# Recommendation tower on one core: gathers by units of 32 rows, z split straight from PSUM, W1 split during the first steps

## The edit

- Gathers fill `emb` by step: six gathers (three units of 32 row slots, two halves) for each of the 16 steps, and `turn_step` is twelve 32x32 matmuls, each on its own 32 partitions. The number of gathers stays 96.
- Masks are made for two picks at once: 13 instructions of 128x1024 in place of 26.
- `raw_mid` lies in the room of `bd`, two buffers, so the loads of two middle tables go out at once, and W1's loads wait only for the split of the small tables. The third middle table is loaded behind W1.
- W1 is split after steps 0, 1, 2 and 3 (3, 3, 3 and 4 blocks), where it was steps 3 to 7.
- Chunk 0 is split too. For chunks 0 to 2, `take(k)` splits each step's `gram` straight from PSUM: ScalarE writes both halves of `z_hi`, VectorE subtracts for `z_lo`. `split_z` is gone.
- `gram`, `z`, `z_hi` and `z_lo` have the samples innermost (`c s` for `s c`): a multiply writes neighbouring columns 16 floats apart, and a weight load of `top1` reads samples side by side.
- `EARLY` is 1 to 12. The last groups [3] and [4, 5] become [3, 4, 5]. The tables of stages are written anew.

The diff's core:

```diff
-EARLY = range(1, 11)
+EARLY = range(1, 13)
-GROUPED = [[0], [1], [2], [3], [4, 5]]
-SPLIT = [1, 2]
+GROUPED = [[0], [1], [2], [3, 4, 5]]
+SPLIT = [0, 1, 2]
-        z_hi = sb("z_hi", [P, P, K1], f32r)
+        z_hi = sb("z_hi", [P, 2, K1, P], f32r)
 def pairs_at(k, b, part):
-            v = gram[part:part + QUAD, k % 2, b // 2, b % 2 * GROUPS * K1:(b % 2 + 1) * GROUPS * K1]
-            return v.rearrange("p (o c) -> p o c", c=K1)
+            v = gram_at(k, b // 2)[part:part + QUAD, :].rearrange("p (c s) -> p s c", c=K1)
+            return v[:, b % 2 * GROUPS:(b % 2 + 1) * GROUPS, :]
 # SP's queue
-            for m in range(1, MIDS):
-                sp.dma_start(raw_mid(m), mids_in[:, m, :, :]).then_inc(mids_here[m], 16)
-            sp.wait_ge(mid_lo_ready, 3 * MIDS)
             for i, part in enumerate(PIECES):
                 sp.dma_start(w1[:, part, :], w1_in[:, part, :]).then_inc(w1_here[i], 16)
+            sp.wait_ge(mid_lo_ready, 3)
+            sp.dma_start(raw_mid(2), mids_in[:, 2, :, :]).then_inc(mids_here[2], 16)
 # turn_step
-                for j, at in parts:
-                    pe.wait_ge(gathered[j], 16 * GROUPS)
-                    chosen = const[:, C_ID + at:C_ID + at + STEP_ROWS]
-                    mm = nc.tensor.matmul(tr[:, 0:STEP_ROWS], emb[:, j, :], chosen, ...)
+                pe.wait_ge(gathered[k], 16 * PER_STEP_GATHERS)
+                for u in range(UNITS):
+                    for q in range(SIDES):
+                        own = slice(QUAD * q, QUAD * (q + 1))
+                        mm = nc.tensor.matmul(tr[own, QUAD * u:QUAD * (u + 1)], emb[own, k, u, :],
+                                              const[own, C_ID + QUAD * q:C_ID + QUAD * (q + 1)], start=True, stop=True)
 # the order on TensorE
-            middle = {7: [(turn, 0)], 11: [(turn, 1)], 13: [(top1, 2, 12)], 14: [(top1, 3, 10)]}
+            middle = {8: [(turn, 0)], 12: [(turn, 1)], 13: [(top1, 2, 5, 8)], 14: [(turn, 2), (turn_y, 1), (top1, 3, 0, 2)],
+                      15: [(turn, 3), (top1, 4), (top2, 2)]}
+            after = {3: [(top1, 0, 0, 2)], 4: [(top1, 0, 2, 6)], 5: [(top1, 0, 6, 9)], 6: [(top1, 0, 9, 12)],
+                     7: [(top1, 0, 12)], 8: [(top1, 1, 0, 3)], 9: [(top2, 0), (top1, 1, 3, 6)], 10: [(top1, 1, 6, 9)],
+                     11: [(turn_y, 0), (top1, 1, 9)], 12: [(top1, 2, 0, 3), (top2, 1), (top1, 2, 3, 5)],
+                     13: [(top1, 2, 8)], 14: [(top1, 3, 2)],
+                     15: [(turn, 4), (start_with_bias,), (top1, 5), (turn_y, 2), (turn, 5), (top2, 3), (turn_y, 3)]}
 # ScalarE, in place of the copy of z's first half and of split_z
+            def take(k):
+                act.wait_ge(gram_half, k + 1)
+                if k not in SPLIT_STEPS:
+                    nc.scalar.copy(z_at(k, 0), pairs_of(k, 0)).then_inc(z_a, 1)
+                    return
+                if k == CHUNKS[SPLIT[2]][0]:
+                    act.wait_ge(h1_ready, 1)
+                nc.scalar.copy(split_at(z_hi, k, 0), pairs_of(k, 0)).then_inc(z_hi_ready, 1)
+                act.wait_ge(gram_ready, k + 1)
+                nc.scalar.copy(split_at(z_hi, k, 1), pairs_of(k, 1)).then_inc(z_hi_ready, 1)
+            after = {0: [(split_w1, 0, 1, 2)], 1: [(split_w1, 3, 4, 5)], 2: [(split_w1, 6, 7, 8)],
+                     3: [(split_w1, 9, 10, 11, 12)], 7: [(copy_h1, 0)], 11: [(copy_h1, 1)], 13: [(copy_h1, 2)],
+                     14: [(copy_h1, 3)], 15: [(copy_h1, 5)]}
 # VectorE, the split form of take, and its masks
+                for half in range(2):
+                    dve.wait_ge(z_hi_ready, before + half + 1)
+                    rest_of_z = nc.vector.tensor_tensor(split_at(z_lo, k, half), pairs_of(k, half),
+                                                        split_at(z_hi, k, half).bitcast(fp32), ALU.subtract)
+                rest_of_z.then_inc(z_b, 1)
-            def mask(g):
-                dve.wait_ge(picked, g + 1)
+            def mask(pair):
+                g = 2 * pair
+                dve.wait_ge(picked, g + 2)
```

More of the change, by code:

```diff
@@ L53 @@
 STEP_ROWS = STEP * GATHERED
[L54 to L62, removed]
-EARLY = range(1, 11)
+UNITS = STEP_ROWS // QUAD
+SIDES = P // QUAD
+HALVES = GROUPS // SIDES
+assert STEP_ROWS % QUAD == 0 and HALVES == 2
+PER_STEP_GATHERS = UNITS * HALVES
+GATHERS = STEPS * PER_STEP_GATHERS
+EARLY = range(1, 13)
 H1, H2 = 512, 256
@@ L459, in top1 @@
                             pe.wait_ge(w1_lo_ready, part.stop)
-                    nc.tensor.matmul(h1p[:, :], z_lo[:, :, k], w1_hi[:, k, :], start=k == 0, stop=False)
-                    nc.tensor.matmul(h1p[:, :], z_hi[:, :, k], w1_lo[:, k, :], start=False, stop=False)
-                    mm = nc.tensor.matmul(h1p[:, :], z_hi[:, :, k], w1_hi[:, k, :], start=False, stop=k == K1 - 1)
+                    of_hi, of_lo = [part[:, SPLIT.index(c) % 2, k, :] for part in (z_hi, z_lo)]
+                    nc.tensor.matmul(h1p[:, :], of_lo, w1_hi[:, k, :], start=k == 0, stop=False)
+                    nc.tensor.matmul(h1p[:, :], of_hi, w1_lo[:, k, :], start=False, stop=False)
+                    mm = nc.tensor.matmul(h1p[:, :], of_hi, w1_hi[:, k, :], start=False, stop=k == K1 - 1)
                 if stop == K1:
@@ L771, in _ @@
                     one_hot(g)
-                if g >= 2:
-                    mask(g - 2)
+                if g % 2 and g >= 3:
+                    mask(g // 2 - 1)
                 if g in (4, 7):
@@ L845, in lay_y, with take @@
                 nc.vector.tensor_copy(yrow[:, at:at + n], h2p[0:1, 256:256 + n]).then_inc(row_ready, 1)
-            def split_z(c):
-                if c > SPLIT[0]:
-                    dve.wait_ge(h1_ready, c)
-                at = CHUNKS[c][0] * PER_STEP
-                for i, part in enumerate(Z_PIECES):
-                    dve.wait_ge(z_hi_ready, len(Z_PIECES) * SPLIT.index(c) + i + 1)
-                    nc.vector.tensor_tensor(z_lo[:, part, :], z[:, at + part.start:at + part.stop, :],
-                                            z_hi[:, part, :].bitcast(fp32), ALU.subtract).then_inc(z_lo_ready, 1)
-            middle = {7: [(relu_h1, 0)], 11: [(relu_h1, 1)], 13: [(copy_h1, 2)], 14: [(last, 2)]}
-            after = {3: [(split_w1, 0)], 4: [(split_w1, 1, 2)], 5: [(split_w1, 3, 4, 5)], 6: [(split_w1, 6, 7, 8)],
-                     7: [(split_w1, 9, 10, 11, 12), (split_z, 1)], 8: [(last, 0)], 10: [(lay_y, 0)],
-                     11: [(split_z, 2), (last, 1)], 12: [(lay_y, 1)], 13: [(relu_h1, 2)],
-                     14: [(copy_h1, 3), (lay_y, 2), (relu_h1, 3), (last, 3), (relu_h1, 4)],
-                     15: [(relu_h1, 5), (last, 4), (lay_y, 3, 4)]}
+            def take(k):
+                if k not in SPLIT_STEPS:
+                    dve.wait_ge(gram_ready, k + 1)
+                    nc.vector.tensor_copy(z_at(k, 1), pairs_of(k, 1)).then_inc(z_b, 1)
+                    return
+                before = 2 * (k - CHUNKS[SPLIT[0]][0])
+                if k == CHUNKS[SPLIT[2]][0]:
+                    dve.wait_ge(h1_ready, 1)
+                for half in range(2):
[3 more added lines that the diff above has]
+                rest_of_z.then_inc(z_b, 1)
+            middle = {10: [(last, 0)], 14: [(relu_h1, 2), (lay_y, 1)], 15: [(relu_h1, 3)]}
+            after = {0: [(split_w1, 0, 1, 2)], 1: [(split_w1, 3, 4, 5)], 2: [(split_w1, 6, 7, 8)],
+                     3: [(split_w1, 9, 10, 11, 12)], 8: [(relu_h1, 0)], 11: [(lay_y, 0)], 12: [(relu_h1, 1), (last, 1)],
+                     15: [(relu_h1, 4), (last, 2), (lay_y, 2), (relu_h1, 5), (last, 3), (lay_y, 3)]}
             spread(0)
```

127 lines of the change are left out of this document (59 added, 68 removed).

## The computation

```python
e = jnp.stack([tbl_0[ids[:, 0]], ..., tbl_49[ids[:, 49]]], axis=1)   # 512 x 50 x 16
gram = jnp.einsum('bid,bjd->bij', e, e)
z = gram[:, _I_IDX, _J_IDX]                  # pairs i < j: 512 x 1225
h = jnp.concatenate([z, dense_ctx], axis=1)  # 512 x 1241
h = jnp.maximum(h @ W_top1 + b_top1, 0.0)    # 512 x 512
h = jnp.maximum(h @ W_top2 + b_top2, 0.0)    # 512 x 256
y = h @ W_top3                               # 512 x 1
```

## Baseline

| | |
|---|---|
| median of 3 runs | 174.19 us (172.78 to 177.21) |
| the profiled execution's own time | 173.31 us |
| its span in the profile | 171.5 us |
| busy, share of the span: TensorE | 135.3 us, 79% |
| VectorE | 100.4 us, 59% |
| ScalarE | 69.9 us, 41% |
| GpSimd (issuing gathers) | 100.3 us, 58% |

### One profiled run, no edit

How to read it: one execution, slowest core, us unless ns; L and a number is a source line. 1 busy time by engine, 2 the same in 40 slices (tenths; PEclk the granted TensorE clock), 3 DMA queues, 4 the chain that set the end, 5 groups by cost and what they waited for, 6 DMA issues and landing times.

```text
span 171.5 us, 4040 instructions
## 1 busy us (share of the span) xinstructions
PE 135.3 (79%) x1638; PEld 97.3 (57%) x1638; DVE 100.4 (59%) x248; ACT 69.9 (41%) x147; POOL 100.3 (58%) x100
## 2 busy tenths in 40 slices
PE   0028698998899997879997769977869899694864
PEld 0024226555577855767875769955859755343421
DVE  3229899899999917946729983146240510716021
ACT  2236464594659608734629902054030401213010
POOL 2777787777878777777777777777776000000000
PEclk9999879999999999999999999999999999999699
DMA  5699999600000898000000001000010000000000
GB/s 127 176 346 371 383 317 307 240 13 4 6 10 6 276 427 294 12 12 10 11 6 8 10 6 12 6 12 6 6 12 6 6 0 0 6 0 0 4 0 0
DMA packets 8084, 14.79 MB, mean 86 GB/s; under 512 B 2817, under 2 KB 5505, under 8 KB 7682
## 3 DMA queue, kind: packets, MB, share of 16 engines
q1 hardware_dynamic: 4418, 12.85, 20.6%
q0 software_dynamic: 3072, 0.79, 4.7%
q10 hardware_dynamic: 576, 0.89, 1.7%
HBM read 14.49 MB, written 0.03 MB: 85 GB/s over the span
## 4 chain that ended last, share of the span: by engine, by line
PE 53%; DVE 25%; DMA 8%; ACT 6%; issue 4%; SPq 2%; DVEq 0%; ACTq 0%
PE h1p L452 11%; DVE bd L797 6%; DMA w<-in_tabs 5%; PE h1p L460 5%; PE gram L516 4%; PE gram L394 4%; PE h1p L461 4%; PE h1p L462 4%; PE gram L396 3%; DVE masked L725 3%; DVE onehot L743 3%; PE gram L452 3%; DVE w_lo L732 2%; DVE z_lo L853 2%; PE h2p L485 2%
## 5 line engine op out<-in xcount | busy, mean ns | idle before, releaser
L304 POOL DMA_INDIRECT emb<-in_table,rows x96 | 100.1, 1042 | 32.0 <-issue 28.9
L797 DVE TENSOR_SCALAR bd<-xt,const 128x200 f32<-128x200 f32 x90 | 23.5, 328 | 32.1 <-ACT xt L644 29.8
L379 PE MATMUL gram<-onehot,hi 128*128 128x512 f32 x23 | 11.9, 516 | 15.2 <-DVE onehot L743 14.6
L516 PE MATMUL gram<-bd,xt 128*32 128x80 f32 x512 | 16.5, 237 | 8.1 <-DVE bd L797 8.1
L452 PE MATMUL h1p<-w,z 128*128 128x512 f32 (+2 forms) x74 | 22.0, 618 | 0.9 <-ACT z L691 0.9
L644 ACT COPY xt<-tr 128x96 f32<-128x96 f32 x16 | 3.9, 241 | 45.1 <-PE tr L424 44.1
L725 DVE SCALAR_TENSOR_TENSOR masked<-z,const,gram 128x512 f32<-128x512 uint8 x26 | 19.0, 737 | 4.2 <-PE gram L370 3.2
L516 PEld LDWEIGHTS gram<-bd,xt 128*32 128x32 f32 x512 | 12.3, 112 | 11.2 <-DVE bd L797 10.3
L379 PEld LDWEIGHTS gram<-onehot,hi 128*128 128x128 f32 x23 | 5.0, 217 | 22.1 <-issue 13.3
L652 ACT ACTIVATE bd<-xt,const 128x200 f32<-128x200 f32 x38 | 15.2, 454 | 1.4
L521 PE MATMUL gram<-bd,xt 128*32 128x24 f32 (+1 forms) x512 | 14.6, 188 | 0.0
(11 more groups left out here) (88 smaller groups left out, 240.3 us busy)
## 6 DMA issues: line engine op xcount, KB each, us to landing
z<-scratch SPq DMA_DIRECT2D x3, 768.0 KB, 6.9
w<-in_mids SPq DMA_DIRECT2D x3, 768.0 KB, 6.5
emb<-in_table,rows POOLq DMA_INDIRECT x96, 2.4
w<-in_w SPq DMA_DIRECT2D x1, 1536.0 KB
w<-in_w SPq DMA_DIRECT2D x1, 1280.0 KB, 7.0
w<-in_tabs SPq DMA_DIRECT2D x1, 1024.0 KB, 9.1
w<-in_w SPq DMA_DIRECT2D x2, 512.0 KB, 4.0
w<-in_tabs SPq DMA_DIRECT2D x1, 896.0 KB, 7.0
```

Source lines behind the costliest of these rows:

```text
L304: pool.indirect_dma_start(out=emb[:, k, o * DIM:(o + 1) * DIM], out_offset=None, in_=table[:, :], in_offset=bass.IndirectOffsetOnAxis(ap=r ...
L379: nc.tensor.matmul(pick[:, g % 4, :], hi[:, g, :], onehot[:, g % NOH, :], start=True, stop=False)
L516: nc.tensor.matmul(pairs_at(k, b, QUAD * t)[:, :, 0:SET], xt[:, k, b, SET * t:SET * t + QUAD], moving[:, :, SET * t:SET * (t + 1)], start= ...
L797: cp = nc.vector.tensor_scalar(bd[:, k % NBD, o, :, :], xt[:, k, :, 0:FIELDS], const[:, C_MASK + o:C_MASK + o + 1], None, ALU.mult)
```

## Timing with the edit

Faster: a run takes 7.4% less time than it did.

The changed kernel takes 161.24 us (median of 4 runs, 160.24 to 163.18), against 174.3 us for the kernel before: a ratio of 0.926, with an interval of 0.916 to 0.935. It was forecast at 164.5 (159.5 to 170). The profiled execution took 161.02 us with a span of 159.2; against the forecast's own sum, 165.0, it is 4.0 shorter. Two later sets timed the same kernel again, at ratios of 0.9247 [0.9198, 0.9296] and 0.927 [0.921, 0.933]; chunk 0 started at 80.50 and 81.56 in their traces.

The account below looks back on a forecast made before the run. The long part was taken as bound by TensorE's work plus waits from stage order. Chunk 0 at 80.4, + 73.4 work + 2.5 idle + 6.94 tail + 1.81 gave 165.0; it said 164.5 us, range 159.5 to 170.

Parts of the forecast that it names:

- the forecast's own sum: Whole kernel: the terms added up to 165.0 us, from which 164.5 was forecast.
- the supply rival: Step 12: cheap transposes and no clock fall bring TensorE there before its gathers, which set the end: 162 us; chance 0.14.
- Start of chunk 0: End of the front: W1's split and subtractions on VectorE delay chunk 0 by 7.1 us, with picking's gain to 80.4.
- The gain in the picking: Picking part, VectorE-bound up to about 47.8 us: masks in pairs gain 1.0 us, bounds 0 and 2.2.
- Pace of the split chunks: Chunks 0 to 2: side-by-side weights give 0.228 us a matmul; chunk 0 gains 3.1 us, chunks 1 and 2 2.2.
- The step's transposes: Each step on TensorE: twelve 32x32 transposes take 0.60 us, +0.28 a step, +3.4 over twelve (+1 to +8).
- TensorE's work in sum: From chunk 0 to chunk 5's end: TensorE's busy time falls from 77.2 to 73.4 us.
- The clock: New front: clock at 1.2 GHz at 81.4 us, +1.6 (0 to 4); chunk 5's low clock goes, -1.6.
- Idle time: TensorE behind chunk 0's start: idle 13.1 us falls to 2.5 (1.5 to 6), mostly waits for h1's copy left.
- the third rival: New splits queue on VectorE and ScalarE, leaving TensorE 0.6 us idle a step: 171.5 us; chance 0.09.
- Losses: Split chunks' weights don't quicken (+3.3) and the sums' step costs 0.15 us a step (+2): 169.5 us; chance 0.17.
- the slower case: Multiply's strided PSUM sums at a quarter rate cost +1.6 us a step, +19: 183 us; decides at 0.73 a step; chance 0.07.

Follow-up runs that it names:

- the run with the tail's order undone: Changed kernel with turn, chunk 4's first layer and chunk 2's top2 behind step 15's multiply again, not ahead of it: 163.28 us, 0.939.
- the second run of the changed kernel: The changed kernel timed again unchanged, as base of the first set of experiments: 161.56 us, 0.9247.
- the earlier chunk 0: Changed kernel with 4 of W1's 13 blocks split ahead of chunk 0's last z, where it was 9: 159.59 us, 0.919.
- the kept clock: Changed kernel plus two unread float32 matmuls on TensorE after each multiply of steps 0 to 3: 158.8 us, 0.914.
- the last version: Changed kernel, 4 W1 blocks in front, one unread matmul a step, EARLY 1 to 11, chunk 2 blocks moved up, top2 behind them: 155.91 us, 0.899.

## Looking back

### Why the prediction was right, and which of its terms were off

The bound was read rightly: the long part is TensorE's work plus waits, and both fell. The size was not: 161.24 lies inside the range of 159.5 to 170, but below the 163 to 168 that the forecast kept for itself, where the supply rival's number (162) stood. That rival's mechanism is not what the profiled execution shows, so the time came near it for another reason, TensorE's smaller work. Going by the forecast's own terms, from its sum of 165.0 to the 161.02 of the profiled execution:

- **Start of chunk 0:** 80.4 forecast, 81.13 found (80.50 and 81.56 in the other runs). The front lost about what was said, 6.9 for 7.1, and the experiment with lighter VectorE work moved it by some 3 us, so it is VectorE's queue. Inside it the pair of subtractions was cheaper (0.56 for 0.74) and the six copies dearer (1.63 for 1.50). The gain in the picking was taken as 1.0, and none arrived: step 0's `bd` starts at 65.44, and did at 65.48. Masks in pairs free VectorE, but some of it waits for the second pick, and from 47.8 on TensorE is the bound.
- **Pace of the split chunks:** 0.228 forecast, 0.23 to 0.24 found with loads of 195 ns, and 0.256 with 353 ns when the layout is undone. Right. The exposed load of the first matmul behind a multiply, which the forecast didn't have as a term, fell too, from 0.49 (106.51 to 107.00) to 0.33; but chunk 0 now has such places as well, 11 in all for 6.
- **The step's transposes: the term that was mis-sized.** The forecast had 1.09 for the multiply and 0.60 for twelve transposes, 1.69 a step, +0.28 over the kernel before, +3.4 in all. Found is 1.49 from transpose to next matmul (88.74 to 90.23), +0.08 over the forecast's base of 1.41, about 1.0 in all: 0.32 for the transposes, below even the lower bound of 0.4, and 1.17 for the multiply. The base itself was read a little low: its four records were 0.42 us in the chain, but 0.51 from start to start (104.84 to 105.35, the lines below this list), and the 1.09 us behind them hold two matmuls of `turn_y` (106.20 and 106.31); other multiplies of that trace take 1.06 to 1.16 up to the next block. Against these the new step costs nothing that can be told. The change of tile form has no such cost as was feared. "TensorEngine Tiling (Array Packing)" of the Trainium skill, Key Properties, says that changing the tiling mode drains TensorE. The transposes begin 0.32 us behind the start of the last split matmul (88.42 to 88.74) where the pace is 0.23: if that is the drain, it is 0.1 us, and the whole step with it costs at most 0.08 more than before. The trace is in keeping with the rule but doesn't prove a drain; the 0.60 that the forecast took was far too high.
- **TensorE's work in sum:** 73.4 forecast, 69.22 found. The transposes are 2.4 of the 4.2; chunk 3, whose matmuls follow each 0.22 us (20 in 4.46) where 0.24 was kept, is 0.4. Some 1.4 us are spread over small terms that I can't put down to rows; up to 1 us of it is the base read too low, above.
- **The clock:** forecast low from about the front on, at a cost of 1.6. Found low from 67.8 to 84.9, at a cost of 1.2 in chunk 0's first six matmuls (0.43 for 0.23) and 0.3 in step 4's transposes and multiply, 1.5. Keeping it up gained 2.8 by the medians, of which the traces show 1.7 to 2.7 as TensorE's work. Chunk 5's low clock went, as forecast, but the run with the tail's order undone doesn't tie it to the order.
- **Idle time:** 13.1 to 2.5 forecast, 1.75 found, as the waits for `z_lo` and `bd` went.
- **The tail:** 6.94 kept, 7.10 found.

TensorE's timeline in the trace of before, for the base of the transposes' term:

```profile
104.84 0.58 PE L424 MATMUL tr<-const,emb 128*128 128x96 f32 x4
105.35 0.35 PE L516 MATMUL gram<-bd,xt 128*32 128x80 f32 x8
```

**Of the rivals,** supply was nearer than its 0.14 says. Its condition was cheap transposes and a clock that doesn't fall; the first came true. In the second run of the changed kernel TensorE waited 0.63 us for step 12's rows, the earlier chunk 0 waited 1.55 us, alone, and 2.77 with the kept clock; the kept clock alone reached step 12 at 109.78 and didn't wait. The forecast's time for the rows was too early, as it spread the 96 gathers evenly and had the 78th start at 107.3. In the trace of before it starts at 108.9, because the slower gathers lie early in the span, and over all traces at 105.9 to 109.6. The time at which TensorE asks was right, 112.37 for 111.9, but by errors that cancel: what the cheap transposes saved ahead of it went into the later start of chunk 0 and the first matmuls behind each stage, which the sum didn't have. Of the third rival, in which the waits move to VectorE's and ScalarE's queues, nothing was seen: VectorE has 31.5 us of work in 71 behind chunk 0. Losses failed by the pace and the sums' layout, and the slower case by the sums' layout, which cost at most 0.08 us of its 0.73 a step.

What stays open: why single gathers take up to 3 us, so that the last starts anywhere from 128.5 to 132.4 in these runs; whether the low clock near the end would have come back; whether the new transposes have a part in the low clock of the front; and what is left of the 1.4 us above.

### What to carry to other kernels

When a reordering removes TensorE's idle time, look at what it will ask for next: here it is the rows for step 12, which arrive up to 3.6 us apart from one execution to the next, so that one and the same kernel waits for them in one execution and not in another. An operand layout is worth pricing at both ends: the loads that read it and the engines that write it. And where the clock has fallen in a stretch in which TensorE waits for another engine, a useless matmul in each hole can be the cheapest edit there is, but it has to fit the hole: two a step gained 2.8 us while VectorE set the pace, and held chunk 0 back once VectorE's load was lighter, where one did not.

### What was not expected of the hardware

- Writing SBUF 13 floats apart costs VectorE 529 ns for 361 and ScalarE 574 for 333 (128x208, from PSUM); reading PSUM 13 floats apart costs nothing (364 for 361).
- A weight load at 13 floats' step costs twice over: in the pace (0.256 for 0.23) and, more per place, in the first matmul behind another stage (0.49 for 0.33).
- The clock fell to its lower level (0.51 over 17 us) in a front in which each step left TensorE waiting 1.0 to 2.5 us for VectorE. With two unread 512-column float32 matmuls in each of these holes it stayed at 1.00, and in the last version, whose holes are shorter, with one.
